# A one-core language-model tower: layer norms by the aggregate operation, another order of masks, projection and finish, and blank matmuls early on

## The chip, the cores and the metric

One of the eight cores of a Trainium2 chip runs the whole kernel. The metric is the device time of one launch in microseconds (us). A kernel's time is the median of its runs; lower is better.

## The reference

Tokens `x` are 8 batches of 512. Each token's row of a 50257 x 64 table is fetched and a positional table is added. Then come one attention layer and one mixture of experts, each behind a layer norm and added to its input:

```
h = W[x] + positional                                  # 8 x 512 x 64, fp32
n = layernorm(h)                                       # (x - mean) / sqrt(var + 1e-5)
q, k, v = split(n @ W_qkv + b_qkv)
w = softmax(where(causal, q k^T / sqrt(64), -inf))     # 512 x 512 in each batch
h = h + (w v) @ W_proj + b_proj
n = layernorm(h)
probs = softmax(n @ router^T)                          # 8 experts
the two best get weights that sum to 1
h = h + n + sum over e of weight_e * (gelu(n @ w1_e + b1_e) @ w2_e + b2_e)
```

## The kernel before

The engines' programs are written out by hand, one per engine, and meet at semaphores; each engine runs its list strictly in the order written. One iteration `i` of `body` works on three batches at once: the attention of batch `i`, the second norm, routing and first expert layer of batch `i - 1`, and what is left of the second layer and the output of batch `i - 2`; it also makes the first norm of batch `i + 1`. Iterations 0, 1 and 2 are written out, 3 to 6 are a loop of two bodies, 7 is written out, and `tail` ends batches 6 and 7. Batches are counted from 0, so "the seventh" is batch 6.

A batch's 512 tokens lie as four tiles of 128 partitions (`Q = 4`). The eight PSUM banks are fixed: `bS0`/`bS1` take the score tiles (line 552) and the hidden layers (lines 632, 633) in turn, `bX` the turned probabilities (573), `bO` the mixed values (578), `bG` the projected queries' side `g` (536), `bT` the turned norms (515, 527), `bM` the projected attention (604), the logits (612) and the turned expert weights (619), `bY` the second layer (658, 666) and the turned output (673). A bank's next user waits for its last reader, so the order written is also the order in which banks come free.

Who does what in an iteration:

- TensorE (PE): score tiles 0 and 1, their causal masks (a bf16 matmul of the identity with a block of -1e30, line 557), the spread of expert weights, the second layer of batch `i - 2`, turns of the probabilities, and so on down `body` (lines 690 to 745). `second_bias` waits for `finished` of the batch before, because both use `bY`.
- VectorE (DVE): `maximum` of each score tile (841), the norms' statistics (`norm_steps`, 791 to 823), `normalise_2` (832), the small routing instructions (872 to 932), `keep_weights` (938, bank `bM` to `cT`), `add_attention` (846, 850), `scale_pair` (945, gate times hidden), `finish` (952).
- ScalarE (ACT): `exp_tile` (407), copies of banks to SBUF (`to_sbuf_1` 394, `to_sbuf_2` 400, `move_turned` 414, `keep_mixed` 448, `keep_g` 442, `keep_output` 428), `gelu_pair` (421). Exp and Gelu need different tables, so `load_function` (436) is called twice an iteration.
- GpSimd (POOL): the row gathers (four indirect DMAs a batch, 291), the embedding's sum (299), the norms' power -0.5 (309), `normalise_1` (319, 322), `split_2` (332, 336), `add_norm2` (340). No gather is left in iterations 6 and 7.
- SyncE (SP): loads at the start, and one store of 128 KB for each finished batch.

A norm of batch `b` takes five steps on DVE: `bn_stats` of the four tiles; `diff` and `both` of the two halves' figures; `between`, `within`, `mean`; `var`; and `xc`, the centred values. `run(norm, n)` puts n of these steps where it stands in DVE's list. Set-up on PE makes the folded weights from 4.3 to 7.5 us, and then PE waits for the first norm at line 515.

## Time and profile before

| | us |
|---|---|
| median of 3 runs | 188.99 |
| the runs | 188.99, 189.0, 184.7 |
| the profiled execution | 185.1 |
| its span, first to last instruction | 183.3 |
| mean granted TensorE clock over the span | 0.898 of 2.4 GHz |

The span leaves out 1.8 us before the first and after the last instruction. Times in the rows below count from the span's start. A row of work in time reads: start, duration, engine, line, operation, what it writes and reads, shape, count, and in brackets how long the engine had been idle and what ended that. A row of a stretch reads: from and to, length, then busy time and instructions of PE, PE's weight loads, DVE, ACT and POOL, the granted clock, DMA's share, GB/s. Granted clock 1.00 is 2.4 GHz and 0.50 is 1.2 GHz.

### The profile page before, as it was taken

What the parts mean: (1) busy time and instruction counts of PE and PEld (TensorE: products, weight loads), DVE (VectorE), ACT (ScalarE), POOL (GpSimd) and SP (SyncE); (2) the same over time, 40 slices, a digit from 0 to 9 for tenths busy, and PEclk for the clock granted to TensorE, in tenths of its full rate; (3) what the DMA queues carried; (4) which work ended last, traced back from release to release, by engine and by line L of the source; (5) the groups of instructions that cost most, each with busy time, mean ns of one, the idle gap of its engine ahead of it and who ended that gap; (6) DMA issues with size and microseconds to landing.
All of it is one profiled execution on the core that took longest, in us unless ns stands there. A gap on an engine that the chain in (4) does not pass through costs nothing.

```text
span 183.3 us, 3150 instructions
## 1 busy us (share of the span) xinstructions
PE 140.8 (77%) x780; PEld 85.5 (47%) x780; DVE 110.4 (60%) x543; ACT 90.9 (50%) x177; POOL 82.4 (45%) x113
## 2 busy tenths in 40 slices
PE   0403779389998977897699997999888978976582
PEld 0302237146753744474346663476546544643350
DVE  1345150777389919872958359570789295766670
ACT  1302234025784767376615773239727874781650
POOL 3848548468536852684248516383154024006000
PEclk9999999955899999999955897557999999996999
DMA  4600100000100010100010101000010001001011
GB/s 92 165 11 7 21 0 14 16 0 12 22 0 2 13 21 0 29 14 14 5 29 5 24 0 30 0 14 14 0 29 0 0 5 29 0 0 29 0 34 29
DMA packets 7967, 3.34 MB, mean 18 GB/s; under 512 B 7122, under 2 KB 7314, under 8 KB 7954
## 3 DMA queue, kind: packets, MB, share of 16 engines
q1 hardware_dynamic: 6544, 1.68, 3.8%
q0 software_dynamic: 1024, 1.05, 3.1%
q10 hardware_dynamic: 386, 0.46, 0.9%
q8 instruction: 5, 0.08, 0.2%
q14 instruction: 8, 0.07, 0.1%
HBM read 2.14 MB, written 1.05 MB: 17 GB/s over the span
## 4 chain that ended last, share of the span: by engine, by line
PE 47%; DVE 22%; issue 13%; ACT 7%; SPq 4%; another core or an unknown queue 4%; DVEq 1%; DMA 1%; ACTq 0%
PE bS L552 9%; PE bX L573 7%; PE bY L666 7%; PE bO L578 5%; DVE stream L850 4%; PE bM L604 3%; DVE stats L802 3%; PE bG L536 2%; PE bT L527 2%; PE bM L612 2%; DVE xc L822 2%; ACT probs L407 2%; PE bS L632 1%; PE bT L515 1%
## 5 line engine op out<-in xcount | busy, mean ns | idle before, releaser
L309 POOL TENSOR_TENSOR rstd<-var,powers 128x4 f32<-128x4 f32 x16 | 16.8, 1047 | 53.1 <-DVE var L819 53.1
L291 POOL DMA_INDIRECT rows<-table,ids_now x32 | 33.4, 1045 | 9.4 <-issue 8.5
L552 PE MATMUL bS<-xT,gT 64*128 64x384 f32 (+3 forms) x64 | 27.9, 606 | 0.8 <-ACT gT L442 0.6
L414 ACT ACTIVATE pT<-bX 128x128 f32<-128x128 f32 (+3 forms) x32 | 14.0, 436 | 24.8 <-PE bX L573 23.7
L573 PE MATMUL bX<-cf,probs 128*128 128x128 f32 x80 | 20.1, 362 | 6.2 <-ACT probs L407 5.6
L421 ACT ACTIVATE hg<-bS,b_col 128x512 f32<-128x512 f32 x32 | 21.7, 687 | 5.6 <-PE bS L633 5.5
L407 ACT ACTIVATE probs<-bS,row_max 128x128 f32<-128x128 f32 (+3 forms) x32 | 16.0, 529 | 12.9 <-DVE row_max L841 10.7
L841 DVE TENSOR_REDUCE row_max<-bS 128x1 f32<-128x128 f32 (+3 forms) x32 | 14.6, 483 | 12.6 <-PE bS L557 12.6
L666 PE MATMUL bY<-hs,w_sb 128*64 128x256 f32 x128 | 18.7, 417 | 0.0
L632 PE MATMUL bS<-x2T,w_hi 128*128 128x512 f32 x32 | 18.2, 568 | 0.0
L436 ACT ACT_TABLE_LOAD x14 | 18.0, 1283 | 0.3
L573 PEld LDWEIGHTS bX<-cf,probs 128*128 128x128 f32 x80 | 11.7, 177 | 12.4 <-ACT probs L407 7.8
L578 PE MATMUL bO<-pT,xn 128*64 128x128 f32 x160 | 16.1, 310 | 0.2 <-ACT pT L414 0.2
L400 ACT ACTIVATE x2T<-bT 128x512 fp32r<-128x512 f32 x8 | 4.8, 597 | 21.8 <-PE bT L527 21.8
L552 PEld LDWEIGHTS bS<-xT,gT 64*128 64x128 f32 x64 | 10.7, 223 | 8.9 <-ACT probs L407 3.5
L578 PEld LDWEIGHTS bO<-pT,xn 128*64 128x64 f32 x160 | 11.6, 152 | 5.8 <-ACT pT L414 3.0
L633 PE MATMUL bS<-x2T,w_lo 128*128 128x512 f32 x32 | 13.5, 423 | 0.0
L938 DVE COPY cT<-bM 96x512 bf16<-96x512 bf16 x8 | 3.4, 421 | 16.7 <-PE bM L619 10.7
L802 DVE BATCH_NORM_STATS2 stats<-stream 128x6 f32<-128x64 f32 (+1 forms) x64 | 9.7, 212 | 5.7 <-POOL stream L299 4.7
L515 PE MATMUL bT<-cf,xn 128*128 128x128 f32 x32 | 6.0, 322 | 8.4 <-DVE b_part L989 8.4
L299 POOL TENSOR_TENSOR stream<-rows,cf 128x256 f32<-128x256 f32 (+1 forms) x8 | 5.8, 724 | 12.9 <-DMA rows<-table,ids_now 12.9
L846 DVE RECIPROCAL row_inv<-bM 128x4 f32<-128x4 f32 x8 | 1.5, 182 | 16.1 <-PE bM L604 16.1
(113 smaller groups left out, 261.0 us busy)
## 6 DMA issues: line engine op xcount, KB each, us to landing
out<-stream SPq DMA_DIRECT2D x8, 128.0 KB, 2.0
rows<-table,ids_now POOLq DMA_INDIRECT x32
cb_f<-const_b ACTq DMA_DIRECT2D x1, 384.0 KB
w_f<-w SPq DMA_DIRECT2D x2, 128.0 KB
cf<-const SPq DMA_DIRECT2D x1, 196.0 KB, 2.7
b_f<-b SPq DMA_DIRECT2D x9, 2.0 KB
w_sb<-w SPq DMA_DIRECT2D x1, 128.0 KB
wqkv<-w_qkv ACTq DMA_DIRECT2D x1, 48.0 KB
```

The lines of the kernel that those rows point to most:

```text
L291: pool.indirect_dma_start(out=rows[:, q, :], out_offset=None, in_=table, in_offset=bass.IndirectOffsetOnAxis(ap=ids_now[:, q:q + 1], axis= ...
L309: pool.tensor_tensor(n["rstd"][:, :], n["var"][:, :], powers[:, 0:Q], ALU.pow).then_inc(mine.sem, 1)
L407: act.activation(probs[:, q, 0:n], bS[q % 2][:, 0:n], ACT.Exp, bias=row_max[:, q:q + 1])\
L421: act.activation(hg[:, a, :], bS[a % 2][:, :], ACT.Gelu, bias=b1_col[:, a:a + 1])\
L436: act.activation(warm[:, :], powers[:, Q:Q + 1], func)
L552: pe.matmul(bS[q % 2][:, 0:n], gT[rows, at:at + P], xT[rows, 0:n], start=True, stop=False)
L573: last = pe.transpose(bX[:, j * P:j * P + P], probs[:, q, at:at + P], ident)
L578: return pe.matmul(bO[half * D:half * D + D, at * P:at * P + P], xn1[:, par, j // 2, j % 2, :], pT[:, q, j, :], start=(j == 0), stop=(j == q))
L632: pe.matmul(bS[a % 2][:, :], w1_hi[:, cols], x2T[:, :], start=True, stop=False)
L666: last = pe.matmul(bY[h * D:h * D + D, 0:T // 2], w2_sb[:, a, :], hs[:, a, h * T // 2:(h + 1) * T // 2], start=False, stop=(a == PAIRS - 1))
L802: last = dve.bn_stats(n["stats"][:, q, :], stream[:, b, q, :])
L841: dve.tensor_reduce(row_max[:, q:q + 1], bS[q % 2][:, 0:n], AXX, ALU.max, negate=True)\
```

## The change

Each norm's variance and mean now come from `bn_aggr`, one instruction for each of the four tiles behind a small pause, and a sum with a tile of 1e-5; `diff`, `both`, `between`, `within` and `mean` are gone. The centring of the second norm (`centre`) moves from the end of an iteration to the next one, just ahead of `normalise_2`.

The order changes on three engines. On PE each mask follows its own score tile, and the tail of the attention goes turned weights, second layer 2, `project_o`, second layer 3, `project_g` where it was turned weights, `project_g`, second layer 2 and 3, `project_o`. On ACT the third exponential comes ahead of `to_sbuf_2` and the second move, `keep_mixed` ahead of `to_sbuf_1`, and both first Gelu pairs ahead of `keep_g`. On DVE `finish` comes ahead of the last norm step and of `scale_pair(i - 1, 1)`.

PE also gets matmuls of a zero tile, 128 x 128 by 128 x 512 in bf16, into bank `bY`, whose result nobody reads: 6 before and 2 inside set-up, 30 behind it, 3 and 3 around the first `project_g`, 15 in iteration 0 and 3 in iteration 1. GpSimd fills the zero tile first of all.

```diff
...
         powers = sb("powers", [P, Q + 1])
+        eps = sb("eps", [P, Q])
         warm = sb("warm", [P, 1])
+        blank = sb("blank", [P, T], BF16)
         stream = sb("stream", [P, B, Q, D])
...
             ln.append(dict(
-                stats=sb(f"stats{k}", [P, Q, 6]), diff=sb(f"diff{k}", [P, Q]), both=sb(f"both{k}", [P, Q, 2]),
-                between=sb(f"between{k}", [P, Q]), within=sb(f"within{k}", [P, Q]), mean=sb(f"mean{k}", [P, Q]),
+                stats=sb(f"stats{k}", [P, Q, 6]), moments=sb(f"moments{k}", [P, Q, 2]),
                 var=sb(f"var{k}", [P, Q]), rstd=sb(f"rstd{k}", [P, Q]), xc=sb(f"xc{k}", [P, Q, D])))
...
                 pool.tensor_tensor(stream[:, b], stream[:, b], xn2[:, :, :], ALU.add).then_inc(resid.sem, 1)
+            pool.memset(blank[:, :], 0.0).then_inc(s_blank, 1)
             pool.memset(powers[:, 0:Q], -0.5).then_inc(s_half, 1)
             pool.memset(powers[:, Q:Q + 1], 0.0).then_inc(s_half, 1)
+            pool.memset(eps[:, :], EPS).then_inc(s_half, 1)
             pool.memset(b2_f[:, :], 0.0).then_inc(s_zeroed, 1)
...
                     exp_tile(i, 1)
+                    exp_tile(i, 2)
                 if has(i - 1):
...
                     move_turned(i, 1)
-                    exp_tile(i, 2)
                     exp_tile(i, 3)
...
                     load_function(ACT.Gelu)
+                if has(i):
+                    keep_mixed(i)
                 if has(i + 1):
                     to_sbuf_1(i + 1)
-                if has(i):
-                    keep_mixed(i)
                 if has(i - 1):
                     gelu_pair(i - 1, 0)
+                    gelu_pair(i - 1, 1)
                 if has(i + 1):
                     keep_g(i + 1)
-                if has(i - 1):
-                    gelu_pair(i - 1, 1)
                 if has(i - 2):
...
                 last.then_inc(unmixed.sem, 1)
+            def keep_clock(n, to=bY):
+
+                for _ in range(n):
+                    pe.matmul(to[:, :], blank[:, 0:P], blank[:, :], start=True, stop=True)
+
             def set_up():
+                pe.wait_ge(s_blank, 1)
+                keep_clock(6)
                 pe.wait_ge(s_prep, PREP_HOM)
...
                 last.then_inc(s_wt_ps, 1)
+                keep_clock(2)
                 pe.wait_ge(s_wt, 2)
...
                     score_tile(i, 0)
+                    mask_tile(0)
                     score_tile(i, 1)
-                    mask_tile(0)
                     mask_tile(1)
+                if peeled(i, 0):
+                    keep_clock(5)
+                if peeled(i, 1):
+                    keep_clock(3)
                 if has(i - 2):
...
                     score_tile(i, 2)
+                    mask_tile(2)
+                if peeled(i, 0):
+                    keep_clock(2)
+                if has(i):
                     score_tile(i, 3)
-                    mask_tile(2)
                     mask_tile(3)
...
                     turn_probs(i, 1)
+                if peeled(i, 0):
+                    keep_clock(3)
                 if peeled(i, 1):
...
                     mix_01(i, par)
+                if peeled(i, 0):
+                    keep_clock(2)
+                if has(i):
                     turn_probs(i, 3)
...
                     turn_weights(i - 1)
+                if has(i - 2):
+                    second_layer(i - 2, 2)
+                if has(i):
+                    project_o(i)
+                if has(i - 2):
+                    second_layer(i - 2, 3)
                 if has(i + 1):
                     project_g(i + 1)
-                if has(i - 2):
-                    second_layer(i - 2, 2)
-                    second_layer(i - 2, 3)
-                if has(i):
-                    project_o(i)
+                if peeled(i, 0):
+                    keep_clock(3)
                 if has(i - 1):
...
             set_up()
+            keep_clock(30)
             pe.wait_ge(s_prep, PREP_ATT)
...
             turn_norm_1(0, 0)
+            keep_clock(3)
             project_g(0)
+            keep_clock(3)
             pe.wait_ge(s_cb, 1)
...
                 dve.wait_ge(mine.sem, mine.at(b, 1))
-                dve.tensor_tensor(n["diff"][:, :], n["stats"][:, :, 1], n["stats"][:, :, 4], ALU.subtract)
-                dve.tensor_tensor(n["both"][:, :, :], n["stats"][:, :, 1:3], n["stats"][:, :, 4:6], ALU.add)\
-                    .then_inc(mine.sem, 1)
-                yield
+                dve.memset(pause[:, :], 0.0)
+                for q in range(Q):
+                    last = dve.bn_aggr(n["moments"][:, q, :], n["stats"][:, q, :])
+                last.then_inc(mine.sem, 1)
+                yield
+                if has(b - 1):
+                    dve.wait_ge(ln_pool[k].sem, ln_pool[k].at(b - 1, 3 - 2 * k))
                 dve.wait_ge(mine.sem, mine.at(b, 2))
-                dve.scalar_tensor_tensor(out=n["between"][:, :], in0=n["diff"][:, :], scalar=0.25,
-                                         in1=n["diff"][:, :], op0=ALU.mult, op1=ALU.mult)
-                dve.tensor_scalar(n["within"][:, :], n["both"][:, :, 1], 1.0 / D, EPS, ALU.mult, ALU.add)
-                dve.tensor_scalar(n["mean"][:, :], n["both"][:, :, 0], 0.5, None, ALU.mult).then_inc(mine.sem, 1)
-                yield
-                dve.wait_ge(mine.sem, mine.at(b, 3))
-                if has(b - 1):
-                    dve.wait_ge(ln_pool[k].sem, ln_pool[k].at(b - 1, 3 - 2 * k))
-                dve.tensor_tensor(n["var"][:, :], n["between"][:, :], n["within"][:, :], ALU.add)\
-                    .then_inc(mine.sem, 1)
-                yield
-                dve.tensor_tensor(n["xc"][:, :, :], stream[:, b], n["mean"][:, :].unsqueeze(2).to_broadcast([P, Q, D]),
-                                  ALU.subtract).then_inc(mine.sem, 1)
+                dve.tensor_tensor(n["var"][:, :], n["moments"][:, :, 1], eps[:, :], ALU.add).then_inc(mine.sem, 1)
+                if k == 0:
+                    yield
+                    centre(k, b)
+
+            def centre(k, b):
+                n, mine = ln[k], ln_dve[k]
+                dve.tensor_tensor(n["xc"][:, :, :], stream[:, b],
+                                  n["moments"][:, :, 0:1].to_broadcast([P, Q, D]), ALU.subtract).then_inc(mine.sem, 1)
             def normalise_2(b):
...
                     dve.wait_ge(resid.sem, resid.at(b - 1))
-                dve.wait_ge(mine.sem, mine.at(b, 5))
+                dve.wait_ge(mine.sem, mine.at(b, 4))
                 dve.tensor_tensor(xn2[:, :, :], n["xc"][:, :, :],
...
                 if has(i - 1):
+                    centre(1, i - 1)
                     normalise_2(i - 1)
-                run(norm1, 2)
+                run(norm1, 1)
                 if has(i - 2):
...
                     add_attention(i)
-                run(norm2, 3)
+                run(norm2)
                 if has(i - 1):
                     scale_pair(i - 1, 0)
-                run(norm2)
-                if has(i - 1):
-                    scale_pair(i - 1, 1)
                 run(norm2)
...
                     finish(i - 2)
+                run(norm2)
+                if has(i - 1):
+                    scale_pair(i - 1, 1)
             set_up_attention()
-            run(norm_steps(0, 0), 5)
+            dve.wait_ge(s_half, 3)
+            run(norm_steps(0, 0), 4)
             set_up_experts()
...
                 routing = route_steps(y)
+                centre(1, y)
                 normalise_2(y)
```

The first lines left out declare semaphores and renumber the norms' counts.

## Rows read from the trace of the kernel before

**Rows 1.** The page: granted TensorE clock in 40 slices.

```profile
PEclk9999999955899999999955897557999999996999
```

**Rows 2.** Busy time in stretches cut at each batch's first turned tile.

```profile
15.88:37.24 21.36, 14.70 (x65) 8.33 (x65) 8.21 (x38) 6.24 (x14) 12.83 (x15) 0.99 0.07 13
37.24:55.71 18.47, 17.36 (x86) 11.01 (x87) 12.24 (x63) 10.78 (x21) 10.30 (x14) 0.73 0.05 8
55.71:73.76 18.05, 14.99 (x97) 9.05 (x97) 13.49 (x69) 11.27 (x22) 10.29 (x14) 1.00 0.05 9
73.76:92.31 18.55, 15.22 (x98) 9.03 (x96) 13.41 (x68) 11.10 (x22) 10.39 (x14) 0.98 0.09 19
92.31:113.51 21.20, 19.21 (x99) 11.74 (x97) 13.45 (x68) 11.10 (x22) 10.36 (x15) 0.74 0.07 16
...
134.69:151.72 17.03, 14.86 (x99) 9.02 (x97) 12.89 (x64) 11.21 (x22) 5.01 (x8) 1.00 0.04 9
151.72:169.67 17.95, 14.49 (x90) 8.53 (x88) 11.48 (x54) 9.82 (x19) 4.83 (x7) 0.92 0.06 14
```

**Rows 3.** PE in order of time: turns and score tiles, early and late.

```profile
15.88 1.09 PE L515 MATMUL bT<-cf,xn 128*128 128x128 f32 x4 [8.39 <-DVE b_part L989]
...
22.21 2.87 PE L552 MATMUL bS<-xT,gT 64*128 64x384 f32 x4
...
29.57 0.90 PE L515 MATMUL bT<-cf,xn 128*128 128x128 f32 x4
...
134.95 1.92 PE L552 MATMUL bS<-xT,gT 64*128 64x384 f32 x4
...
141.44 0.60 PE L515 MATMUL bT<-cf,xn 128*128 128x128 f32 x4
```

**Rows 4.** PE, ACT, DVE in time, where batch 6 hands over to 7.

```profile
150.62 0.30 PE L658 MATMUL bY<-cT,b_rows 96*64 96x256 bf16 x2 [1.15 <-DVE stream L952]
...
149.60 0.20 ACT L436 ACTIVATE warm<-powers 128x1 f32<-128x1 f32 x1
150.80 0.37 ACT L407 ACTIVATE probs<-bS,row_max 128x128 f32<-128x128 f32 x1 [1.00 <-DVE row_max L841]
...
150.15 0.42 DVE L952 TENSOR_TENSOR stream<-bY,stream 128x256 f32 x1
150.48 0.61 DVE L841 TENSOR_REDUCE row_max<-bS 128x1 f32<-128x128 f32 x2
```

**Rows 5.** PE, ACT, DVE in time, middle of iteration 6.

```profile
141.97 1.09 PE L578 MATMUL bO<-pT,xn 128*64 128x128 f32 x14
...
143.83 0.70 PE L536 MATMUL bG<-xT,m_sb 128*128 128x256 f32 x2 [0.42 <-ACT xT L394]
...
145.47 0.71 PE L604 MATMUL bM<-wvp,zT 128*128 128x130 f32 x4
...
143.20 0.58 ACT L394 ACTIVATE xT<-bT 128x512 f32<-128x512 f32 x1
...
143.45 0.42 DVE L938 COPY cT<-bM 96x512 bf16<-96x512 bf16 x1 [0.79 <-PE bM L619]
```

**Rows 6.** DVE in time, the same copy in iteration 2.

```profile
66.97 0.42 DVE L938 COPY cT<-bM 96x512 bf16<-96x512 bf16 x1 [2.98 <-remote]
```

**Rows 7.** DVE in time, third row maximum of batch 6.

```profile
137.07 0.56 DVE L841 TENSOR_REDUCE row_max<-bS 128x1 f32<-128x384 f32 x1 [0.47 <-PE bS L557]
```

**Rows 8.** Line 814 (ns min/median/max); DVE in time, three 8-wide maxima.

```profile
L814 DVE TENSOR_SCALAR mean<-both x16: 156/163/699, 12.5 to 164.2; 128x4 f32<-128x4 f32 x16
...
139.48 0.29 DVE L877 MAX8 top<-l_sb 128x8 f32<-128x8 f32 x3
```

**Rows 9.** PE in time: end of set-up; two 512-column bf16 matmuls.

```profile
6.81 0.68 PE L688 MATMUL bG<-bp_row,last_row 1*128 1x64 f32 x2
...
168.18 0.61 PE L650 MATMUL bG<-cT,cb 96*128 96x512 bf16 x1
...
175.63 0.38 PE L650 MATMUL bX<-cT,cb 96*128 96x512 bf16 x1
```

More of the change, by code:

```diff
@@ L1033, in body @@
                 run(norm2)
+                if has(i - 2):
+                    finish(i - 2)
+                run(norm2)
                 if has(i - 1):
                     scale_pair(i - 1, 1)
-                run(norm2)
-                if has(i - 2):
-                    finish(i - 2)
             set_up_attention()
-            run(norm_steps(0, 0), 5)
+            dve.wait_ge(s_half, 3)
+            run(norm_steps(0, 0), 4)
             set_up_experts()
```

11 lines of the change are left out of this document (6 added, 5 removed).

## The prediction

> **What bounds the kernel now.** I read the page's clock line first: it falls to 5 in three places, in slices 9 and 10, 21 and 22, and 26 and 27, and dips to 6 in slice 37 [rows 1]. So I cut the span into stretches, one a batch, and compared like with like. A stretch at full clock takes 18.05 and 18.55 us, the one without gathers 17.03; those with the clock at 0.74 or below take 21.2 (the one from 113.51 to 134.69 repeats the row of 92.31 at 21.18 us, clock 0.71), and the second 18.47 though it lacks the second layer [rows 2]. At full clock PE works 14.9 to 15.2 us of such a stretch, so some 2.2 to 3.3 us are waits of PE; at low clock 19.2 of 21.2, so PE is the bound there.
>
> The first stretch must be read with care. The clock stands at 0.99 in it [rows 2], and at 9 in every early slice [rows 1], but the work says otherwise: four turned tiles take 1.09 us at 15.88 and 0.60 us late in the kernel, score tiles 2 and 3 take 2.87 against 1.92 [rows 3]. The turns of the next batch at 29.57 take 0.90, part low and part high [rows 3]. I take it that nothing was recorded before the first change and that PE ran at 1.2 GHz until about 30 us.
>
> The waits at full clock lie in two places. Where one batch hands over to the next, ACT has its table at 149.80 and waits 1.00 us for the row maximum, which stands behind `finish` in DVE's list; PE waits 1.15 us for the same `finish` [rows 4]. In the middle, the mixed values are complete at 143.06, but `project_o` starts at 145.47, behind `project_g`, which waited 0.42 us for its copy, and behind four matmuls of the second layer [rows 5]; `add_attention`, the second norm and `finish` all hang on it.
>
> **The change part by part.** Sums are against the profiled execution: span 183.3, time 185.1, so 1.8 us around it. The median shown, 188.99, is 3.9 us above that execution, and 184.7 just below; I read this spread as a clock that falls once more or once less.
>
> *Blank matmuls, the start.* Set-up's last matmul ends at 7.49, and PE's next work is at 15.88 [rows 9, 3]. A 512-column bf16 matmul costs 0.23 us more at low clock than at high (0.61 against 0.38) [rows 9]; 512 columns at 2.4 and 1.2 GHz are 0.21 and 0.43 us, and I take these as the pitch. The block of 30 then takes 6.4 us all high, ending at 14.1, free, or 12.8 us all low, ending at 20.5, 4.6 us late. With the clock up after ten of them it takes 8.6 and ends near 16.3. I take +0.5, bounds 0 and +4.6. The 8 before it lie in waits of set-up; at worst they move the folded weights by 0.4, and these have 3 us to spare before the embedding is summed. GpSimd's new fills stand ahead of its wait for the token numbers. The 15 blanks in iteration 0 take 3.2 us at high clock; PE is idle 6.66 us of that stretch [rows 2], so most are covered. I take +1.0, bounds 0 and +3.2; the 3 of iteration 1 are covered while DVE finishes the norm.
>
> *What the clock gives back at the start.* Of the 14.70 us of PE work in the first stretch about 10.5 lie before 30 us. The pairs give ratios of 1.8 and 1.5 [rows 3]; at 1.6 they shrink by 3.9, and nearly all of it is in the chain from tile to exponential to turn. I take -4.0, bounds -1.5 and -4.5. In iteration 1 the bound is the stretch that looks most like it at full clock, 18.05, less some 2.0 us for the second layer's work that batch -1 doesn't have, plus 0.5 for what that work hid: 16.5 against 18.47, so -2.0, bounds 0 and -3.
>
> The Trainium skill speaks against a gain of that size: "TensorE: Matmul & The Clock Gate", What's actually happening, says that "the ramp penalty is <1% of a typical kernel span". By it the start would be worth under 1.85 us, estimated from the page and the 185.1. The pairs above contradict it as far as this kernel goes, since PE does 10.5 us of work at low clock.
>
> *Norms.* For each of 16 norms five instructions go, of which line 814 is typical: 0.16 us alone, up to 0.70 when something holds it up, 0.16 median [rows 8]. Four aggregates, a pause and a longer dependency come. No row shows the aggregate; the nearest are the 8-wide maxima, three in 0.29 us [rows 8], so about 0.45 with the pause, against about 0.5 for what goes. I take 0 in steady state, bounds -0.5 and +0.4 each where DVE is late, which I allow for four of them; in iteration 0, where DVE runs from the projection to the next row maximum without a break and the centring leaves that stretch, -1.0. The stalls that go are a matter of the Trainium skill's "SBUF - State Buffer", Who interferes with whom: VectorE and GpSimd share a port pair, `tensor_scalar` can want both, and an instruction with one SBUF input outside those modes does not contend. The 0.70 in line 814's row agrees; if all such stalls sat on the path the sum would be 2 to 4 us lower, but DVE is idle 4 us of a stretch.
>
> *Middle of an iteration.* Now `project_o` needs the weights' copy (ends 143.87), the mixed values' copy (first after the table, about 143.6) and second layer 2 (0.5 us): 143.95 in place of 145.47 [rows 5], so DVE's last part starts 1.5 us earlier. `project_g` comes after and no longer waits, which gives PE 0.42. Everything PE does from `spread_weights(0)` on is therefore 0.4 earlier, not 1.5; so are both late Gelus and the Exp table.
>
> *Hand-over.* `finish` passes the last norm step and one `scale_pair`, 0.75 us. With the 1.5 that is more than the waits it ended, so the row maximum comes before the table, and next late is ACT: 1.00 plus 0.4 earlier than now [rows 4]. PE's 1.15 goes the same way.
>
> *Masks and third exponential.* The maximum of tile 2 waits 0.47 us for a mask that stood behind score tile 3 [rows 7]; it now runs beside that tile. This gives 0.2 to 0.5, unless the exponential put ahead of `to_sbuf_2` delays the logits; the two come due within 0.3 us of each other by my working.
>
> Together 1.6 us in an iteration without gathers: 17.03 becomes 15.4, still above PE's 14.86. With gathers it must be less. In iteration 2 the same copy of the weights starts at 66.97 after 2.98 idle, not 0.79, and its releaser is named remote [rows 6, 5]: the signal of PE's turned weights comes late there. Then `project_o` can't move, and `project_g`, now behind it, goes later. I put such an iteration at 1.1, bounds 0 and 1.6.
>
> *The clock later on.* It falls right after the hand-over, where PE is emptiest. With those waits gone I expect it to stay up: 21.20 and 21.18 go to 18.3, together -5.8, and the low part of the last stretch (0.92) is worth -0.8.
>
> **Sum.** Start -4.0 +0.5 +1.0 -1.0 = -3.5. Iteration 1, -2.0 and order -0.8, -2.8. Order: iterations 2 to 5, 4 x 1.1; 6, 1.6; 7 and the tail, 2.0, where `finish` and the projection count once more; -8.0. Clock -6.6. Total -20.9: span 162.4, time 164.2.
>
> **Rivals.** *The clock still falls* in two mid-kernel stretches, because the score tiles wait for table and exponentials anyway. For: PE keeps some wait there, about 0.5 us by my working, and the six like hand-overs now differ little while only two of them lost the clock, so the outcome hangs on small things. Against: PE's wait for `finish` goes. 164.2 + 5.8 = 170.0.
>
> *Late signals* meet every iteration with gathers once the clock is up, 1 to 5. For: both stretches at full clock with gathers are over 1 us longer than the one without [rows 2]. Order then gains 0.4 there: 5 x 0.7 = 3.5 more, 167.7.
>
> *A cheap start.* The waits for ACT and DVE, not PE, set iterations 0 and 1: of the 6.0 that I count from the clock there (4.0 and 2.0) only the lower bounds come back, 1.5 and 0, and the first tiles' 0.8: 164.2 + 3.7 = 167.9. Against it stands 17.36 busy of 18.47 [rows 2]. The Trainium skill's rule on the ramp, above, would come to about this.
>
> *Slower.* The blanks, all zeros, never bring the clock up. Then the block of 30 costs 4.6 and the 15 blanks 6.4 less some 2.5 of waits, together 8.5, nothing comes back from the clock, and it still falls later. If the order gives half of what I count, 4.0, the time is 185.1 + 8.5 - 4.0 = 189.6. It is slower by over 2% from the point where the order returns less than 4.8 us. Nothing in the profile shows what zero data does to the clock, so I can't exclude it.
>
> **How the numbers follow.** Forecast 0.50, clock falls 0.20, late signals 0.12, cheap start 0.12, slower mechanism 0.06. The low end takes the good bounds: order 1.6 everywhere (-2.5), blanks free (-1.5), four norms at -0.5 (-2), and 1 of the clock's bounds: 157. The high end holds the clock rival together with late signals (173.5) and some of the norms' bound: 176. A measurement of this kernel tells about 2% from no change. Faster by over 2%: all but the slower mechanism and a mixture of misfortunes, 0.92; within 2%, 0.04; slower 0.04.
>
> **What would show it.** Turned tiles near 16 us at 0.60; clock at 1.00 in all stretches after the start; stretches of 15.4 without gathers and about 17.2 with; `project_o` right after one pair of the second layer; the first exponential of a batch released by the table, not by DVE; PE's wait for `finish` gone. Wrong it would be if the block of 30 ends past 17 us, if the clock line still has fives, if `project_o` waits for the weights' copy in iterations 1 to 5, or if the aggregates take 0.2 us or more apiece and DVE ends last again.

## The result and the profile after

The changed kernel takes 173.56 us (median of 10 runs, 173.21 to 174.55), the kernel before 186.71 in the same set (10 runs, 182.24 to 190.07): ratio 0.947, 95% interval 0.943 to 0.952. It is faster by 5%, where 164.2 was forecast. A kernel's median is of all its runs, while a ratio compares only those runs of each kernel that lie near its fastest, because both kernels lose the clock more often in some executions than in others. The profiled execution took 176.0 us (span 174.2). It has two short stretches at low clock, at 65.3 and 102.9 us, and each costs 1.6 us. Most other runs seem to lack them: their mean granted clock is 0.96, against 0.941 here.

The clock line and the stretches of the changed kernel, cut as in [rows 1, 2]:

```profile
PEclk9999999985899996999999987999999999999579
```

```profile
34.32:53.09 18.77, 16.57 (x87) 10.64 (x87) 11.05 (x64) 10.80 (x21) 12.00 (x15) 0.82 0.05 8
53.09:72.35 19.26, 16.71 (x98) 9.77 (x96) 13.25 (x67) 11.40 (x22) 10.05 (x13) 0.91 0.07 14
72.35:90.01 17.66, 15.09 (x99) 9.04 (x97) 12.79 (x67) 11.22 (x22) 10.04 (x13) 1.00 0.09 16
90.01:109.26 19.25, 16.70 (x99) 9.90 (x97) 13.16 (x67) 11.29 (x22) 10.04 (x13) 0.91 0.07 15
109.26:126.94 17.68, 15.08 (x99) 9.04 (x97) 12.73 (x67) 11.22 (x22) 10.04 (x13) 1.00 0.07 15
126.94:142.44 15.50, 15.01 (x99) 9.03 (x97) 12.39 (x66) 11.18 (x22) 5.02 (x7) 1.00 0.04 9
142.44:174.20 31.76, 24.32 (x140) 13.50 (x138) 18.78 (x89) 15.71 (x29) 5.06 (x7) 0.89 0.05 13
```

The stretch without gathers is 15.50, with 0.49 us of idle PE. Those with gathers at full clock are 17.67, with 2.6 us of idle PE: 2.2 us longer for the same work of PE. Where that idle time lies is seen in iteration 2. First the start and then this middle, in order of time:

```profile
7.91 8.01 PE L682 MATMUL bY<-blank 128*128 128x512 bf16 x30
15.79 0.63 PE L518 MATMUL bT<-cf,xn 128*128 128x128 f32 x4
...
61.41 0.42 PE L622 MATMUL bM<-cb,comb_part 128*96 128x128 bf16 x4
...
62.14 1.01 POOL L293 DMA_INDIRECT rows<-table,ids_now  x1 [0.30 <-issue]
63.81 0.38 ACT L452 ACTIVATE zT<-bO 128x256 f32<-128x256 f32 x1 [2.23 <-remote]
63.87 0.42 DVE L966 COPY cT<-bM 96x512 bf16<-96x512 bf16 x1 [2.51 <-remote]
...
64.44 0.69 PE L607 MATMUL bM<-wvp,zT 128*128 128x130 f32 x4 [2.02 <-DVE cT L966]
```

The block of 30 ends at 15.9 and the first turned tiles take 0.63 us, as fast as late in the kernel [rows 3]. In the middle PE has turned the weights by 61.83, yet DVE's copy of them starts at 63.87, "released by remote". PE's signal arrives 2.0 us after the work that gives it, and the mixed values' signal 2.4 us late. In this document such a late signal is called held. It begins while GpSimd issues its four indirect DMAs (58.1 to 63.2 here). PE, which now has `project_o` next, waits 2.02 us; before, `project_g` and the second layer stood there. Over the kernel this is the largest idle row of PE, and the aggregates are cheap:

```profile
L607 PE MATMUL bM<-wvp,zT 128*128 128x130 f32 x32 | 5.5, 294 | 9.2 <-DVE cT L966 8.7
L837 DVE BATCH_NORM_AGGREGATE moments<-stats x64: 145/149/179, 12.2 to 154.8; 128x2 f32<-128x6 f32 x64
```

At the hand-over (between iterations 2 and 3) the waits of [rows 4] are gone: neither PE's second layer nor ACT's first exponential has a bracket.

```profile
71.15 0.42 DVE L869 TENSOR_REDUCE row_max<-bS 128x1 f32<-128x256 f32 x1 [0.29 <-PE bS L560]
...
71.26 0.30 PE L661 MATMUL bY<-cT,b_rows 96*64 96x256 bf16 x2
...
71.45 0.35 ACT L411 ACTIVATE probs<-bS,row_max 128x128 f32<-128x128 f32 x1
```

The terms of the forecast against the two profiled executions, with 17.67 in place of the two stretches that were disturbed:

| part of the span | forecast | measured |
|---|---|---|
| up to batch 1's first turned tile | -3.5 | 37.24 to 34.32: -2.9 |
| iteration 1 | -2.8 | 18.47 to 18.77: +0.3 |
| iterations 2 to 5, order and clock | -4.4 -5.8 | 78.98 to 70.68: -8.3 |
| iteration 6 | -1.6 | 17.03 to 15.50: -1.5 |
| iteration 7 and tail | -2.0 -0.8 | 31.57 to 31.76: +0.2 |
| sum | -20.9 | -12.3 |

### The profile page after: what moved, and what is told of

Its sections match the earlier page's. It is cut to its first block, busy times and chain, and to the rows that moved or that the text cites. A ratio compares the mean times of both kernels' runs of the same rounds, so it can differ in the third digit from the quotient of the medians.

```text
span 174.2 us, 3260 instructions
## 1 busy us (share of the span) xinstructions
PE 149.7 (86%) x842; PEld 85.6 (49%) x842; DVE 107.0 (61%) x543; ACT 91.7 (53%) x177; POOL 82.8 (48%) x115
## 4 chain that ended last, share of the span: by engine, by line
PE 45%; issue 15%; DVE 12%; POOL 11%; another core or an unknown queue 6%; DMA 6%; ACT 2%; POOLq 1%; DVEq 0%; ACTq 0%
PE bS L555 9%; PE bY L669 6%; POOL rows L293 5%; DMA rows<-table,ids_now 5%; PE bS L635 3%; PE bS L636 3%; PE bM L615 3%; PE bX L576 3%; PE bG L539 2%; POOL rstd L311 2%; PE bM L607 2%; PE bT L530 2%; PE bO L581 2%; ACT x2T L404 2%
## 5 line engine op out<-in xcount | busy, mean ns | idle before, releaser
L555 PE MATMUL bS<-xT,gT 64*128 64x128 f32 (+3 forms) x64 | 25.7, 481 | 0.0
L411 ACT ACTIVATE probs<-bS,row_max 128x128 f32<-128x128 f32 (+3 forms) x32 | 16.8, 524 | 15.1 <-DVE row_max L869 15.0
L418 ACT ACTIVATE pT<-bX 128x128 f32<-128x128 f32 (+3 forms) x32 | 14.0, 437 | 18.2 <-PE bX L576 16.8
L635 PE MATMUL bS<-x2T,w_hi 128*128 128x512 f32 x32 | 19.6, 611 | 0.0
L682 PE MATMUL bY<-blank 128*128 128x512 bf16 x62 | 18.3, 438 | 1.3 <-POOL blank L344 1.3
L576 PE MATMUL bX<-cf,probs 128*128 128x128 f32 x80 | 16.2, 304 | 1.5 <-ACT pT L418 1.3
L581 PE MATMUL bO<-pT,xn 128*64 128x128 f32 x160 | 14.4, 288 | 0.5 <-ACT pT L418 0.5
L607 PE MATMUL bM<-wvp,zT 128*128 128x130 f32 x32 | 5.5, 294 | 9.2 <-DVE cT L966 8.7
L581 PEld LDWEIGHTS bO<-pT,xn 128*64 128x64 f32 x160 | 10.4, 139 | 5.2 <-ACT pT L418 2.6
L576 PEld LDWEIGHTS bX<-cf,probs 128*128 128x128 f32 x80 | 9.6, 149 | 6.4 <-issue 3.3
L555 PEld LDWEIGHTS bS<-xT,gT 64*128 64x128 f32 x64 | 9.4, 184 | 5.3 <-issue 2.4
L682 PEld LDWEIGHTS bY<-blank 128*128 128x128 bf16 x62 | 6.2, 107 | 8.4 <-issue 3.1
```

Of the source, the lines that this page charges most:

```text
L411: act.activation(probs[:, q, 0:n], bS[q % 2][:, 0:n], ACT.Exp, bias=row_max[:, q:q + 1])\
L555: pe.matmul(bS[q % 2][:, 0:n], gT[rows, at:at + P], xT[rows, 0:n], start=True, stop=False)
L576: last = pe.transpose(bX[:, j * P:j * P + P], probs[:, q, at:at + P], ident)
L581: return pe.matmul(bO[half * D:half * D + D, at * P:at * P + P], xn1[:, par, j // 2, j % 2, :], pT[:, q, j, :], start=(j == 0), stop=(j == q))
L635: pe.matmul(bS[a % 2][:, :], w1_hi[:, cols], x2T[:, :], start=True, stop=False)
L682: pe.matmul(to[:, :], blank[:, 0:P], blank[:, :], start=True, stop=True)
```

## What holds PE's signals

Kernels that leave out or replace part of the computation were run once; the others four to ten times.

*No late gathers* (outputs of batches 2 to 7 use batch 1's rows).

```diff
...
+                if isinstance(i, int) and i + 2 <= 1:
+                    gather(i + 2)
                 if has(i + 2):
-                    gather(i + 2)
```

> The changed kernel, but the table's rows are fetched for batches 0 and 1 only; later batches embed the rows that lie there (so their values are wrong). Theory G: the four indirect DMAs of an iteration, running on GpSimd while PE turns the weights, are what makes PE's signals late; then no signal is late, iterations 2 to 5 take about 15.5 us as iteration 6 does, and the time is about 162. Theory T (ScalarE's table load, which stands in the same place in every iteration, does it alone): signals stay 2.3 us late, time 173 to 176. Theory B (the loop's first pass and jumps cost the time, not the signals): 173 to 176 too, with 19.3 and 17.7 in turn.

159.61 us. Iterations 1 and 2 of this kernel:

```profile
33.95:48.66 14.71, 13.59 (x87) 8.40 (x87) 11.11 (x64) 10.87 (x21) 6.25 (x10) 1.00 0.00 1
48.66:64.29 15.63, 15.13 (x98) 9.03 (x96) 13.11 (x67) 11.28 (x22) 5.82 (x9) 1.00 0.04 10
```

PE has the work of before, 15.1 us, in 15.63 instead of 17.66, and no signal of PE is late. Iteration 1 falls from 18.77 to 14.71. The gathers, or what goes with them, cost 2 us in each of iterations 2 to 5 and 4 in iteration 1, where the changed kernel also had 6.8 us of low clock and this one none.

*No change of table* (Exp in place of Gelu, and a 1280-column copy of ScalarE where the table load stood).

```diff
...
-                act.activation(hg[:, a, :], bS[a % 2][:, :], ACT.Gelu, bias=b1_col[:, a:a + 1])\
+                act.activation(hg[:, a, :], bS[a % 2][:, :], ACT.Exp, bias=b1_col[:, a:a + 1])\
...
-                act.activation(warm[:, :], powers[:, Q:Q + 1], func)
+                act.activation(scratch[:, 1, :], scratch[:, 0, :], ACT.Copy)
```

> The changed kernel with the exponential in place of Gelu, so that no table is loaded inside the loop, and a ScalarE copy of 1280 columns (about 1.3 us) where each table load stood (the experts' values are wrong). Gathers stay. Theory G (gathers alone): mixed values and turned weights are still signalled 2.0 to 2.4 us late in iterations 2 to 5, time 173 to 176. Theory T (table load alone) and theory GT (it takes both at once; iteration 0 has gathers and no load and is not late, iteration 6 has the load and no gathers and is not late): no late signal, time about 163.

177.48 us, above the 173 to 176 expected, in an execution with one fall of the clock more (at 15.7) than the changed kernel's. `cT` in iterations 2 to 5 still starts after 2.63 to 2.68 us "remote". So it doesn't take the table load to hold the signals.

*Gathers elsewhere*: they wait for the turned weights and fall into the hand-over. GpSimd does the second norm's power ahead of the embedding.

```diff
...
                 if has(i + 2):
+                    if has(i - 1):
+                        pool.wait_ge(ct_done.sem, ct_done.at(i - 1))
...
                     gather(i + 2)
+                if has(i):
+                    inverse_deviation(1, i)
...
```

> The changed kernel, but GpSimd starts an iteration's gathers only when PE has signalled the turned weights, does the second norm's power next, and embeds after that. Nothing is left out. Theories G and GT: no signal is late, project_o starts 2.0 us after the mixed values' last matmul instead of 4, iterations 2 to 5 take 15.5 to 16.5 (the second norm's power may wait for the last gather, up to 1 us), time 164 to 168. Theory T: signals stay late, time 174 to 178, since the power now also comes later.

172.58 us (171.35 to 180.19), ratio 0.935 (0.917 to 0.953), where 164 to 168 was expected. The late signals moved with the indirect DMAs. Those of the middle are on time, 0.04 us behind the turned weights. That of the second score tile, whose mask ends at 70.94 between iterations 2 and 3, is 1.0 us late there and at the next two hand-overs; at the one behind them the first tile's is 1.8 us late.

```profile
70.71 0.23 PE L566 MATMUL bS<-cb 128*128 128x128 bf16 x1
71.94 0.42 DVE L875 TENSOR_REDUCE row_max<-bS 128x1 f32<-128x256 f32 x1 [1.25 <-PE bS L566]
```

*Plain transfers* (with the middle undone, below; SyncE fetches the same number of rows by ordinary DMAs, not those that the tokens name).

```diff
...
+                    for q in range(Q):
+                        sp.dma_start(rows[:, q, :], table[(i * Q + q) * P:(i * Q + q + 1) * P, :])\
...
-                    gather(i + 2)
...
```

> The middle undone (as m1), and the rows of batches 2 to 7 come by plain DMAs that SyncE issues at the same point of the program, four a batch, 128 rows of 256 bytes each, rows 0 to 127 and so on of the table in place of the tokens' (so the values are wrong). Theory G1 (GpSimd's own work for an indirect DMA holds PE's signals up): no late signal, iterations 2 to 5 about 15.6, time 160 to 163. Theory G2 (the DMA traffic of 256-byte rows does it, whoever asks): signals late by about 2 us as before, time 168 to 171.

164.15 us, stretches of 15.8 to 16.1, no late signal. As many bytes land in the same buffer without holding a signal, so it takes GpSimd's indirect DMAs. But the plain ones are issued within 1.75 us (56.5 to 58.2 in iteration 2), a burst of indirect ones takes 5.1. So it isn't shown which part holds the signals: GpSimd's own execution, its DMA queue, or transfers at that very moment.

*Fewer bursts* (batches 1 and 2 take batch 0's rows).

```diff
...
                 if has(i + 2):
-                    gather(i + 2)
-                    may_gather(i + 2)
+                    if not (isinstance(i, int) and i + 2 <= 2):
+                        gather(i + 2)
+                        may_gather(i + 2)
...
```

> The kernel with the middle undone, and no rows fetched for batches 1 and 2 (they take batch 0's rows, so those two outputs are wrong); batch 3's indirect DMAs, in iteration 1, are then the second burst of the kernel instead of the fourth. It asks why the bursts of set-up and of iteration 0 hold no signal. If the hold needs a number of bursts before it (a ring that has filled), batch 3's and batch 4's bursts now hold nothing: iteration 1 comes to about 17, iteration 2 to about 15.6, and the hold begins at batch 5 in iteration 3. If it hangs on where PE stands, batch 3's burst holds the turned weights about 2.5 us as before: iteration 1 at 18.2, 2 to 5 at 16.9, the time 168.5 to 169.5 either way for the second, 166 for the first.

167.21 us, which is neither of the two outcomes expected. Batch 4's burst, the third of this kernel, holds the turned weights 2.5 us (they end at 59.92, their copy starts at 62.40); the third of the changed kernel, in iteration 0, holds nothing. So a count of bursts before it isn't the condition. Batch 3's burst was over (44.6) before the weights were turned (45.5), so it could hold nothing there.

## The new middle, and a split of the gathers

*Middle undone*: the changed kernel with PE's `project_g` and both parts of the second layer ahead of `project_o` again, and ScalarE's `to_sbuf_1` ahead of `keep_mixed`.

```diff
...
+                if has(i + 1):
+                    project_g(i + 1)
                 if has(i - 2):
                     second_layer(i - 2, 2)
+                    second_layer(i - 2, 3)
                 if has(i):
                     project_o(i)
-                if has(i - 2):
-                    second_layer(i - 2, 3)
-                if has(i + 1):
-                    project_g(i + 1)
```

> The changed kernel with the middle of an iteration as before: on PE project_g, second layer 2 and 3, then project_o; on ScalarE to_sbuf_1 ahead of keep_mixed. If late signals took the middle's gain, as I now hold: in iterations 2 to 5 project_g and the second layer fill PE's wait, which gives 0.5 to 1 us back each, and 6 and 7 lose about 1 us each, so 170 to 174. If the middle's order was worth what the prediction said in every iteration: 177 to 180.

169.45 us (169.08 to 170.41), ratio 0.922 (0.910 to 0.934): 4.1 under the changed kernel. The same place in iteration 2:

```profile
61.64 0.67 PE L539 MATMUL bG<-xT,m_sb 128*128 128x256 f32 x2 [0.50 <-issue]
62.24 1.08 PE L669 MATMUL bY<-hs,w_sb 128*64 128x256 f32 x8
63.56 0.38 ACT L452 ACTIVATE zT<-bO 128x256 f32<-128x256 f32 x1 [2.07 <-remote]
63.62 0.42 DVE L965 COPY cT<-bM 96x512 bf16<-96x512 bf16 x1 [3.15 <-remote]
...
64.19 0.68 PE L607 MATMUL bM<-wvp,zT 128*128 128x130 f32 x4 [0.87 <-DVE cT L965]
```

The signals are as late as ever, but PE works on instead: 1.75 us of `project_g` and second layer stand in the gap, its wait is 0.87, and the stretch 16.88.

*More blanks* on top: 8 in iteration 1, 13 in the tail.

```diff
...
+                if peeled(i, 1):
+                    keep_clock(5)
...
+                keep_clock(6, bT)
...
```

> The changed kernel with its middle undone (as m1) and 21 more blank matmuls where PE stands idle and the clock then fell: 5 ahead of turn_norm_2 and 3 ahead of the logits in iteration 1; 6, 3 and 4 in the tail, ahead of turn_norm_2, the logits and turn_weights of the last batch, into banks that come free there. Theory C (the clock lost in iteration 1 and the tail is what the prediction counted and the change did not bring): no low clock in either place, iteration 1 goes from 18.25 to about 16.7, the tail from 31.5 to about 30, time 166 to 167.5. Rival (waits of VectorE and ScalarE set these stretches whatever the clock, and the blanks only delay): 169 to 171.

168.63 us (168.35 to 169.25), where 166 to 167.5 was expected if the clock was the cause. From 4.9 to 165.3 us nothing is at low clock now. But iteration 1 stays at 18.39 and the gain is 0.8 in all, because now its signals are held:

```profile
46.96 0.42 DVE L974 COPY cT<-bM 96x512 bf16<-96x512 bf16 x1 [3.06 <-remote]
...
47.53 0.68 PE L607 MATMUL bM<-wvp,zT 128*128 128x130 f32 x4 [2.16 <-DVE cT L974]
```

*More work in the gap*, on the kernel with more blanks: ScalarE does both Gelu pairs ahead of `keep_mixed`, and on PE a half of the second layer moves ahead of `project_g`, together with a first layer that stood behind `project_o`.

```diff
...
+                if has(i - 2):
+                    second_layer(i - 2, 2)
+                if has(i - 1):
+                    first_layer(i - 1, 2)
                 if has(i + 1):
                     project_g(i + 1)
...
```

> The more-blanks kernel with another middle: ScalarE does the first Gelu pair ahead of to_sbuf_1 and the second ahead of keep_mixed; PE does first_layer 2 and project_g between second layer 2 and 3, and project_o after them. Theory L (PE, VectorE and ScalarE all stand at late signals for 2 us while work that waits for none of them is queued behind): 0.5 to 1 us less in each of iterations 1 to 5, time 165 to 167. Rival (the projection and with it VectorE's chain only come later, and iterations 6 and 7 lose): 168.5 to 171.

169.11 us (167.97 to 169.41), stretches 16.7 to 16.8 where the kernel with more blanks has 16.8 to 17.1: no gain in the time that can be told.

*Split gathers*: of a batch's four indirect DMAs, two go behind the embedding's sum of the batch before, two stay. This is the kernel with more blanks otherwise, and GpSimd's loop over iterations 2 to 5 is written out.

```diff
...
                 if has(i + 2):
-                    gather(i + 2)
+                    gather(i + 2, (2, 3))
                     embed(i + 2)
+                if has(i + 3):
+                    pick(i + 3)
+                    may_gather(i + 3)
+                    gather(i + 3, (0, 1))
...
```

> The best kernel so far, with a batch's four indirect DMAs split: two of them right behind the embedding's sum of the batch before, in a stretch of 2.8 us in which GpSimd waits for the second norm, and two in the old place behind normalise_1. GpSimd's list is written out in place of its loop. It computes the whole reference. If the hold on PE's signals lasts as long as the burst of indirect DMAs, a burst of two (2.4 us in place of 5.2) holds them about 1.2 us in the middle and about as long near the end of the second norm, where nobody on the path waits for PE: the stretches come to about 16.2, the time to 165 to 167. Rival: each burst, short or long, holds PE's signals for over 2 us; then the middle stays as it is and the hand-over gets late signals too, stretches 17.5 to 18.5, time 172 to 178.

164.28 us (163.13 to 166.05), with the whole computation and every gather. The copy waits for PE's own signal, not for "remote", and starts 0.04 us after the weights are turned, in iterations 1 to 5 alike; the mixed values' copy follows theirs by 0.6 us, as in iteration 6, which has no gather. That the loop was written out isn't the cause, since iteration 1 stands outside the loop in both kernels: there the weights' signal was 2.6 us late before the split and is 0.04 late now. Iterations 2 to 5 come to 15.98, 16.10, 15.81, 15.94, what the plain transfers gave.

```profile
62.26 0.42 DVE L975 COPY cT<-bM 96x512 bf16<-96x512 bf16 x1 [0.68 <-PE bM L623]
```

*The change as it is, split*: the same edit on the changed kernel, with its new middle.

> The changed kernel as it is (norms, blanks, the new order with its new middle), but with a batch's indirect DMAs split two and two, as in the run before, and GpSimd's list written out. It computes the whole reference. If the hold on PE's signals is what took the order's gain away, the new middle now has nothing against it: PE's 2.02 us ahead of the projected attention go, iteration 2 to 5 come to 15.6 to 15.8 as they did without late gathers, iteration 1 to about 16, the time to 162 to 164.5, which is the forecast. Rival: the new middle is dearer by itself (project_g behind the projection delays the next batch), and undoing it gave its 4 us for that reason: then these stretches stay 0.5 to 1 us above the 15.8 to 16.1 of the split run with the middle undone, time 166 to 169.

165.21 us (163.12 to 168.28), ratio 0.900 (0.890 to 0.910), 0.7 above what was expected. Iterations 1 to 3 and the middle of iteration 2:

```profile
34.15:52.19 18.04, 15.22 (x87) 9.47 (x87) 11.08 (x64) 10.77 (x21) 12.32 (x15) 0.91 0.06 12
52.19:67.74 15.55, 15.06 (x98) 9.03 (x97) 12.98 (x67) 11.28 (x22) 10.10 (x13) 1.00 0.08 18
67.74:83.38 15.64, 15.05 (x99) 9.04 (x97) 12.57 (x67) 11.11 (x22) 10.10 (x13) 1.00 0.08 18
```

```profile
60.85 0.42 DVE L967 COPY cT<-bM 96x512 bf16<-96x512 bf16 x1 [0.57 <-PE bM L623]
...
61.42 0.68 PE L608 MATMUL bM<-wvp,zT 128*128 128x130 f32 x4
```

PE's wait of 2.02 us is gone and the five stretches of iterations 2 to 6, with and without gathers, are 15.5 to 15.6, 0.4 under those of the split kernel with the middle undone. So the new middle is right by itself; with held signals it is 0.8 us the dearer (17.67 against 16.87 in iterations 2 to 5).

*The kernel before, split.*

> The kernel before, unchanged but for the same split of the indirect DMAs and GpSimd's list written out. It computes the whole reference. It says how much of the split's gain needs the new order. Late signals cost the kernel before about 1 us in each iteration with gathers at full clock (18.05 and 18.55 against 17.03 without): with the split these come to 17.0 to 17.2, and where PE's waits at the hand-over stay at 1.15 us or more the clock goes on falling mid-kernel. Time 180 to 185, 2 to 4 per cent under the kernel before, and the change on top of it then gives 18 to 20 us, what was forecast for it. Rival: the split shortens PE's lists' waits so that DVE or ACT is next late everywhere, the stretches stay above 17.5, and the change on top gives 22 or more.

187.11 us where 180 to 185 was expected, against 183.19 (182.66 to 185.27) for the kernel before beside it. The four runs are 177.63, 185.14, 189.07 and 189.79, too far apart to tell a gain or a loss; the profiled execution is the slowest. One iteration ran undisturbed at clock 1.00, in 17.22. But its clock line has more fives than [rows 1], and the first fall mid-kernel comes 0.5 us after PE's wait for `finish`:

```profile
PEclk9999999955599999555999999699655999996579
```

```profile
74.31 0.30 PE L659 MATMUL bY<-cT,b_rows 96*64 96x256 bf16 x2 [1.21 <-DVE stream L953]
```

At full clock the change then is worth 17.22 - 15.58 = 1.6 us an iteration, now in iterations with gathers too. That is the 1.6 that the forecast gave the order alone; some 0.2 to 0.3 of it are the norms' (below), so the order's part is about 1.3 to 1.4.

*The clock once nothing is held*: the split change with the 21 further blanks.

> The changed kernel with its new middle, the split of the indirect DMAs, and the 21 further blank matmuls of the earlier run in iteration 1 and in the tail. It computes the whole reference. The split left one stretch out of line, iteration 1 with 18.04 us at a clock of 0.91, and the last stretch at 0.86. If that is the clock alone, the blanks hold it: iteration 1 comes to 15.8 to 16.4, the last stretch to 31.0, the others stay at 15.5 to 15.6, and the time is 160 to 162, the fastest of all. Rival: the further blanks take PE's time where the new middle left it no wait; iteration 1 stays above 17 and the time at 163 to 165.

164.06 us (163.99 to 164.13), ratio 0.890 (0.881 to 0.899), where 160 to 162 was expected. Iteration 1 is 16.45 in place of 18.04, the last stretch 30.6 in place of 31.3. So the clock was worth 1.6 in iteration 1, where with held signals it gave nothing. But 3.2 us went at the start. Here the clock rose early and the block of blanks ended at 12.95; batch 1's first two indirect DMAs, ahead of the first norm's power on GpSimd, put that off from 12.7 to 14.5 us; so PE was idle for 3.99 us, and the clock fell at 18.3.

```profile
6.74 6.21 PE L683 MATMUL bY<-blank 128*128 128x512 bf16 x28
16.94 0.63 PE L519 MATMUL bT<-cf,xn 128*128 128x128 f32 x4 [3.99 <-DVE b_rows L1035]
```

In the run with more blanks and no split the clock rose as early, PE was idle 2.49 us at this place, and it didn't fall. In the split change it rose at 12.8, which left the block no idle time behind it. The length of the idle time doesn't decide alone, though: with the middle undone it was 2.93 us and no fall followed, while the runs without a change of table and with fewer bursts lost the clock (at 15.7 and 16.0) behind 2.35 and 2.34 us.

*That pair put behind the first norm.*

```diff
...
-            may_gather(1)
-            gather(1, (0, 1))
...
+                if i == -1:
+                    may_gather(1)
+                    gather(1, (0, 1))
...
```

> The kernel of the run before, with batch 1's first two indirect DMAs behind normalise_1 of batch 0 instead of ahead of the first norm's power. It computes the whole reference. With the pair ahead of it the power began at 14.5 us instead of 12.7, PE stood idle that much longer behind the block of blanks, and the clock was low from 18.3 to 25.2, so batch 1's first turned tile came at 37.31 against 34.15. If that pair is the cause, the power is back at 12.7, no low stretch follows 5 us, that tile comes at 34.2 to 34.5, and the time is 160.5 to 161.5. Rival: the clock there hangs on something else (the later pairs, in iteration 0); then the low stretch stays and the time is 162.5 to 164.

162.10 us (162.00 to 162.18), ratio 0.883 (0.877 to 0.889): the fastest, and no low stretch between 12.7 us and the last microsecond. Batch 1's first turned tile comes at 34.51, as expected. The time missed the 160.5 to 161.5 expected by 0.6: iteration 1 takes 17.24, in which PE waits 1.34 us for the second norm where the run before waits 0.57. As its clock rose late (12.7), the profiled execution doesn't show whether an early rise would now be safe; the four times, within 0.2 us, say that none of them lost 3 us there.

## The parts alone

*Without the blanks*: every `keep_clock` of the change left out.

> The changed kernel without any blank matmul. If the blanks' 2.9 us up to the second batch's first turned tile (37.24 to 34.32) are the clock's: low clock until about 30 us, and 2.5 to 4 us slower than the change, 176 to 178. If the norms and the order did it: 173 to 174.

179.60 us (176.90 to 180.83), ratio 0.980 (0.968 to 0.993), where 176 to 178 was expected. By the medians the blanks are worth 6 us of the change. The two profiled executions, which both have two short falls mid-kernel, differ by 2.3 (spans 176.4 and 174.2), 2.2 of it before batch 1's first turned tile (36.49 against 34.32); no trace shows where the other executions lose the rest. The clock is low up to 31.2, from 38.0 to 48.3, and falls at 85.8 and 123.4 once more. The first of these falls stands 1.2 us behind the middle's wait:

```profile
84.65 0.68 PE L607 MATMUL bM<-wvp,zT 128*128 128x130 f32 x4 [2.18 <-DVE cT L966]
```

*The norms alone*: the kernel before with the aggregates in the places of the old steps.

> The kernel before with the aggregate norms alone, its steps where the old ones stood, the centring too. The prediction's value: no change in steady state, 1 us at the start, ratio 0.99 to 1.00. If the stalls of the removed instructions lay on the path: 0.97 to 0.98.

176.78 us (176.66 to 177.56), ratio 0.977 (0.960 to 0.994). By the medians it is 8.0 under the kernel before beside it, 184.79, which loses the clock in a varying number of iterations; the profiled execution of this one is at full clock from 48.6 to 174.9. Its stretches of iterations 2 to 6 are 18.02, 18.14, 17.83, 17.96 and 16.80, where [rows 2] has 18.05 and 18.55 with gathers and 17.03 without: 0.2 to 0.3 less. So the norms, which the forecast put at nothing in steady state, are a large part of what the whole change gives, and most of it comes through the clock. The last stretch, with no fall and in the old order, takes 30.6. In the hand-over of [rows 4] PE waits 0.92 to 1.20 us instead of 1.15 to 1.49:

```profile
72.39 0.30 PE L660 MATMUL bY<-cT,b_rows 96*64 96x256 bf16 x2 [0.93 <-DVE stream L949]
```

*Norms and blanks, old order.*

> The kernel before with the aggregate norms and the change's blank matmuls, and nothing of its order. If the parts add up (norms alone 176.8; blanks 2.9 us up to the second batch's first turned tile): 173.5 to 175, about the change's own 173.4, so that the order as a whole is worth nothing; the middle undone gave 169.4, so the rest of the order would be worth 4 to 5 and the middle cost as much. If the order carries part of the gain: 176 or more.

177.95 us (177.52 to 178.77): the parts don't add up to the 173.5 to 175 expected in that case, and with the old order the blanks bring nothing on top of the norms. Batch 1's first turned tile comes at 34.32 instead of the 36.94 of the norms alone, 2.6 us earlier, and undisturbed stretches are the same 17.8. But the clock is low at 75.4 to 78.8 and 89.1 to 99.3, where the norms alone kept it up, and those two iterations take 19.27 and 19.91.

```profile
PEclk9999999955999999969965799999999999997597
```

PE's waits for `finish` ahead of the two are 0.93 and 1.21, as long as where the norms alone lost nothing (0.93 and 1.20). So the length of the last wait alone doesn't tell whether the clock falls.

## Why the prediction was wrong

The direction was right, and so were the start, the clock in iterations 4 and 5, and iteration 6. The size was not: -20.9 forecast, -12.3 on the undisturbed stretches. Three terms failed: the order in iterations 2 to 5, because PE's signals are held; iteration 1, for the same reason and the clock's; and the order in iteration 7 and the tail, which is worth nothing. Step by step:

- **Start, right.** Blanks -2.5 in the forecast (-4.0 +0.5 +1.0), -2.6 measured between the norms alone and norms with blanks. Zero operands do raise the clock: at 10.7 us here, at 31.2 without the blanks. The norm's share was -0.3, not -1.0.
- **Order in iterations 2 to 5, "4 x 1.1": the step that failed in its mechanism.** It took the late signals, seen in [rows 6], for a limit on the gain in some iterations, and gave 12 in 100 to their being in all of them. They are in all four, and the new middle puts PE's next instruction behind the two signals that are held. The term came to 70.68 for 78.98, of which 5.8 is the clock: -2.5, the norms' part included. Against norms and blanks in the old order, 17.82 and 17.79, the new order's 17.66 and 17.68 are only 0.1 an iteration, less than the rival's 0.4. With the signals free the change gives 1.6 here as well.
- **Iteration 1, "-2.0 and order -0.8", the largest miss, 3.1 us.** Two causes. The clock fell again, 38.0 to 44.8. And where it didn't, the held signals kept iteration 1 at 18.39; the same kernel with the split takes 16.36. The bound "like the stretch at full clock less the second layer" left out that PE's own work ahead of the middle gets faster and meets the burst earlier. With both removed it is 16.4, against 15.7 in the forecast (16.5 less the order's 0.8). That last 0.7 wasn't followed up; without gathers iteration 1 takes 14.71, so the indirect DMAs, with GpSimd busy for 12.4 us of it against 6.3, are a lead.
- **Tail, "-2.0 and -0.8", missed by 3.0.** Up to the last batch's second norm the change brought 0.56 us (14.53 to 13.97 from its first turned tile). `finish` and the projection don't "count once more": no `project_g` stands in iteration 7 to be passed, and nothing behind it is reordered. From there on the clock took it back: low for 6.8 us (160.9 to 167.7) instead of 3.4. With the clock up, that last stretch is 30.6, and the norms alone in the old order, also with the clock up, take 30.6 too. So the order's -2.0 measured nothing there, and what is left is the clock's, -1.0 (31.6 to 30.6) for -0.8.
- **Clock in iterations 4 and 5, -5.8, right**: they came from 21.20 and 21.18 to the 17.67 of full clock, with the other parts' 0.6 an iteration inside; the profiled execution shows it in iteration 5 (17.68), while iteration 4 had one of its short falls (19.25). That it falls "where PE is emptiest" was a fair guide only: the place moved from the hand-over to the middle with the longest wait, and the rival of a fall mid-kernel came true in the profiled execution.
- **Norms, priced at 0**, are worth 0.2 to 0.3 us a stretch. Alone they gave a ratio of 0.977, where the whole change gives 0.947. PE's wait at the hand-over is 0.25 us less; that this is what keeps the clock up is likely but not shown, since norms and blanks together lost it behind the same waits.
- **Iteration 6, -1.6**, measured -1.5, of which 0.2 are the norms' (17.03 to 16.80). The hand-over's waits are gone, as said.
- The Trainium skill, "TensorE: Matmul & The Clock Gate", What's actually happening, puts the ramp under 1% of a span. Here leaving the blanks out costs 2.3 us of 176 between the profiled executions, and 6 by the medians, so the measurement decides against it for this kernel.
- Two slips in the working, both under half a microsecond: the rival of late signals takes 0.7 off iteration 1 too, whose order term is 0.8 and not 1.1 (3.2 in all, not 3.5), and "order 1.6 everywhere" is -2.8, not -2.5.

Open: why the burst of four in iteration 0 holds no signal, by what path GpSimd's indirect DMAs hold PE's signals (the plain transfers were over sooner, so they don't settle it), and which of several like waits is followed by a fall of the clock.

## What to carry to other kernels

Look at what releases a wait before counting on it. In this kernel a "remote" releaser next to a burst of GpSimd's indirect DMAs meant that PE's signal was held, and an instruction moved behind that signal waits with it. Two bursts of two in place of one of four freed it here, at no cost in work. Count a gain of the clock or of the order for an iteration only after asking what is next late there, and don't copy the gain of one iteration to those in which the passed instruction doesn't exist.

## What the hardware showed beyond that

- Beside four indirect DMAs in a row on GpSimd (each 1.01 us, 0.30 apart) signals of PE arrive up to 2.8 us late, though not in iteration 0. With two and two, the turned weights' signal comes 0.04 us after the work. Beside four ordinary DMAs of as many rows, no signal is late.
- 30 blank matmuls of zeros took 8.0 us at the start, the clock rising at 10.7; in other runs at 4.2 to 13.2. After an early rise a fall followed behind 3.99, 3.71, 2.35 and 2.34 us of idle PE, and none behind 2.49 and 2.93.
- A side that is freed need not pay: the kernel before with free signals had three of four runs at 185 to 190, against 182.7 to 185.3 without, and its profiled execution was at low clock for longer.
- An aggregate takes 0.149 us, all 64 of them between 145 and 179 ns.
